# A mixture-of-experts stage with its attention contexts kept by half, its last experts split earlier, and its expert numbers packed in pairs

### What is the reference?

```python
logits = xt @ Wr.T + bias                       # xt: 1024 x 256, Wr: 16 x 256
topk_val, topk_idx = jax.lax.top_k(jax.nn.softmax(logits), 2)
w = topk_val / (topk_val.sum(-1, keepdims=True) + 1e-9)
y_e = (silu(xt @ Wg[e]) * (xt @ Wu[e])) @ Wd[e]  # only the two chosen e count
routed = sum_k w_k * y_{topk_idx_k}
shared = (silu(xt @ sWg) * (xt @ sWu)) @ sWd
x = x + tanh(g_ffn[1]) * (routed + shared)
```

### What was edited?

- `PT` is kept as `[128, 2 halves of the tokens, 8 head pairs, 512]`; the four first output tiles read the first half alone. The last group of experts is loaded after the fourth tile, its upper and lower parts are made before the second half of the layer norm is over, and the first half of `xnT1` is written before the outputs end. Other tiles of the stage are laid out anew (`xT` takes the memory of `N`).
- The lower part of the second half's transposes moves from POOL to DVE (`lower_part(3, 1, ...)`), in two pieces between the steps of the routing.
- On PE the router's first half moves ahead of the last transposes, the second half of the shared expert behind `slot_tokens`, its last products (`shared_down(2)` and `(3)`) into the first pair of the loop; the counts of the bridges change. `hidden_lower(1)` moves from POOL to DVE. Half of the shared expert's additions to `X` move into the loop.
- The one-hot rows are made by 16 operations with a scalar per partition on 16-bit numbers, in the place of 4 operations on two 32-bit tensors.
- The expert numbers of a pair are packed into one number; PE loads one register for a pair, and makes both addresses from it once.

Core of the diff (the same new layout of `PT` is also used by all that reads or writes it, left out here):

```diff
@@ -112,7 +112,9 @@
...
-        PT = split_at("PT", [P, HP, TOK], SPT, HP * TOK)
+        PT = split_at("PT", [P, 2, HP, HALF], SPT, HP * TOK)
@@ -139,14 +141,16 @@
...
-        (FX, FS, FH, FT, FG, FN, FD, FHT, FR) = columns(2 * TOK, TOK, TOK, 2 * TOK, XG * DM, DM * 2, DM * 2, 4 * DM)
-        FX, FS, FH, FT, FG, FN, FD, FHT, FR = (2 * (E1 + 1) * PACKF + w for w in (FX, FS, FH, FT, FG, FN, FD, FHT, FR))
+        FS, FH, FT, FN, FEND = (2 * (E1 + 1) * PACKF + w for w in columns(TOK, TOK, 2 * TOK, 2 * DM))
+        FX, FG, FD, FHT, FR = (SPT + HP * TOK + w for w in columns(2 * TOK, XG * DM, 2 * DM, 4 * DM))
+        assert FEND <= FX
...
-        xT = split_at("xT", [P, 2, 2 * DM], FT, TOK)
+        xT = [part[:].rearrange("p h d -> p (h d)")[:, 0:4 * DM].rearrange("p (i d) -> p i d", i=2) for part in N]
@@ -364,8 +371,9 @@
...
 load_experts(3)
+sp.wait_ge(at[1].o, NT // 2)
+load_experts(4)
 sp.wait_ge(at[1].o, NT)
-load_experts(4)
 sp.dma_start(table[:], tables).then_inc(sparse.table, 16)
@@ -529,17 +537,9 @@
...
                                 ALU.subtract).then_inc(s.h, 1)
-    for e in range(WGROUPS[0][1], WGROUPS[3][1]):
+    for e in range(WGROUPS[0][1], E1):
         expert_lower(e)
     hidden_lower(0)
-    for b in range(2):
-        pool.wait_ge(ln[3].hi, ln[3].before + 2 + b + 1)
-        tk = slice((4 + 2 * b) * P, (6 + 2 * b) * P)
-        nc.gpsimd.tensor_tensor(xs[1][:, :, tk], xnT1[:, :, tk], xs[0][:, :, tk].bitcast(F32),
-                                ALU.subtract).then_inc(ln[3].lo, 1)
-    for e in range(*WGROUPS[4]):
-        expert_lower(e)
     pool.wait_ge(s.table, 16)
@@ -551,8 +551,6 @@
...
-        if j == 3:
-            hidden_lower(1)
@@ -997,9 +997,11 @@
...
         last.then_inc(s.bt, 1)
-    def expert_of(i, b):
-        j = first_of(i) + b
-        return pe.value_load(eid[0:1, j:j + 1], min_val=0, max_val=E1 - 1)
+    def experts_of(i):
+        pair = pe.value_load(eid[0:1, i:i + 1], min_val=0, max_val=E1 * E1 - 1)
+        first, second = (pair & (E1 - 1)) * (2 * PACKF), (pair & (E1 * (E1 - 1))) * (2 * PACKF // E1)
+        return [first, second] if i else [second]
     flat_we = WE[:].rearrange("p e a c -> p (e a c)")
@@ -1011,8 +1013,8 @@
...
-            w_hi = flat_we[:, bass.ds(e * (2 * PACKF) + c * DM, DM)]
-            w_lo = flat_we[:, bass.ds(e * (2 * PACKF) + PACKF + c * DM, DM)]
+            w_hi = flat_we[:, bass.ds(e + c * DM, DM)]
+            w_lo = flat_we[:, bass.ds(e + PACKF + c * DM, DM)]
@@ -1045,42 +1047,43 @@
...
     shared_gate_up(0)
-    bridge(10, 5)
+    router(0)
+    bridge(3, 5)
     transpose_tiles(3, 1, (6, 7))
-    router(0)
     router(1).then_inc(s.routed_pe, 1)
-    bridge(8, 5)
+    bridge(15, 5)
+    ranks()
+    bridge(1, 2)
+    positions()
     pe.wait_ge(l.lo, l.before + 4)
+    shared_down(0)
+    shared_down(1)
+    slot_tokens()
     shared_gate_up(1)
-    ranks()
-    shared_down(0)
-    positions()
-    shared_down(1)
-    bridge(24, 2)
-    slot_tokens()
-    bridge(10, 2)
     pe.wait_ge(s.routed_dve, EXPERTS_OF)
-    of = {i: [expert_of(i, b) for b in range(width(i))] for i in range(2)}
-    shared_down(2)
-    shared_down(3)
+    of = {i: experts_of(i) for i in range(2)}
     pe.wait_ge(s.wlo, E1 + 1)
+    bridge(4, 2)
     block_transposes(0)
     block_transposes(1)
+    pe.wait_ge(s.hid, 2)
     for i in range(NPAIR):
-        if i < 2:
-            pe.wait_ge(s.x, 6 + 2 * i)
         for b in range(width(i)):
             block_gate_up(i, b, of[i][b])
-            if i + 2 < NPAIR:
-                of.setdefault(i + 2, []).append(expert_of(i + 2, b))
-                if width(i) == 1:
-                    of[i + 2].append(expert_of(i + 2, 1))
             if i and b == 0:
...
         if i + 2 < NPAIR:
+            of[i + 2] = experts_of(i + 2)
+        if i == 0:
+            shared_down(2)
+            shared_down(3)
+        if i + 2 < NPAIR:
             block_transposes(i + 2)
         if i:
+            if i < 3:
+                pe.wait_ge(s.x, (2, 8)[i - 1])
             block_down(i - 1, of.pop(i - 1))
@@ -1379,44 +1382,43 @@
...
         copy(yout[:, i % YB, 0:n], psum[6 + i % 2][:, 0:n]).then_inc(s.by, 1)
+    def whole(t, bank):
+        src = psum[bank][:].rearrange("p (c k) -> p c k", c=NCH)
+        copy(xnT1[:, :, t * P:(t + 2) * P], src).then_inc(s.whole, 1)
     for k in (2, 3):
...
             expert_upper(e)
-            if e == WGROUPS[2][1] - 1:
-                normalise(3, 0)
-                transposed_tiles(3, 0, (0, 1))
-    def whole(t, bank):
-        src = psum[bank][:].rearrange("p (c k) -> p c k", c=NCH)
-        copy(xnT1[:, :, t * P:(t + 2) * P], src).then_inc(s.whole, 1)
-    act.wait_ge(at[1].o, NT)
+    normalise(3, 0)
+    act.wait_ge(s.w[4], 16)
+    expert_upper(13)
+    transposed_tiles(3, 0, (0, 1))
+    act.wait_ge(at[1].o, NT // 2)
     for b in range(2):
...
         whole(2 * b, b)
+    expert_upper(14)
+    expert_upper(15)
     shared_gates(0)
...
         whole(4 + 2 * b, 6 + b)
+    hidden_upper(0)
     transposed_tiles(3, 1, (6, 7))
-    act.wait_ge(s.w[4], 16)
-    expert_upper(13)
     act.wait_ge(s.table, 16)
     copy(ones_bf[:], table[:, TONE:TONE + P])
+    copy(iota_bf[:], table[:, TIOTA:TIOTA + P])
     copy(before_bf[:], table[:, TU:TU + P]).then_inc(s.masks, 1)
-    hidden_upper(0)
-    expert_upper(14)
-    expert_upper(15)
-    shared_gates(1)
     act.wait_ge(s.routed_dve, SHIFTED)
...
                          scale=table[:, TTOK + NT:TTOK + NT + 1]).then_inc(s.btok_act, 1)
+    shared_gates(1)
     hidden_upper(1)
@@ -1818,11 +1819,14 @@
...
     V.tensor_tensor(mx[5][:], mx[1][:], mx[0][:], ALU.subtract).then_inc(s.routed_dve, 1)
+    lower_part(3, 1, (6, 7), [0])
     dve.wait_ge(s.routed_pe, RANKS)
...
                     ALU.mult).then_inc(s.routed_dve, 1)
+    lower_part(3, 1, (6, 7), [1])
     dve.wait_ge(s.routed_pe, POSITIONS)
@@ -1830,25 +1834,42 @@
...
     link(V.tensor_copy(pos[:], posf[:]))
+    V.tensor_scalar(offs[:], pos[:], P - 1, None, ALU.bitwise_and)
     link(V.tensor_scalar(blk[:], pos[:], 7, None, ALU.arith_shift_right))
...
                     ALU.is_equal).then_inc(s.routed_dve, 1)
-    link(V.tensor_scalar(offs[:], pos[:], P - 1, None, ALU.bitwise_and))
-    for q in range(4):
-        V.tensor_tensor(onehot[:, 4 * q:4 * q + 4, :],
-                        table[:, TIOTA:TIOTA + P].unsqueeze(1).to_broadcast([P, 4, P]),
-                        offs[:, 4 * q:4 * q + 4].unsqueeze(2).to_broadcast([P, 4, P]),
-                        ALU.is_equal).then_inc(s.onehot, 1)
-    shared_hidden(1)
+    link(V.tensor_copy(offsf[:], offs[:]))
+    dve.wait_ge(s.masks, 1)
+    for q in range(2 * NT):
+        op = V.tensor_scalar(onehot[:, q, :], iota_bf[:], offsf[:, q:q + 1], None, ALU.is_equal)
+        if q % 4 == 3:
+            op.then_inc(s.onehot, 1)
     dve.wait_ge(s.routed_pe, INDEX)
...
     link(V.tensor_tensor(ecmp[0:1], psum[4][0:1, E1:2 * E1].unsqueeze(1).to_broadcast([1, NCOL, E1]),
-                         table[0:1, TIOTA:TIOTA + NCOL].unsqueeze(2).to_broadcast([1, NCOL, E1]), ALU.is_le))
+                         table[0:1, TIOTA - 1:TIOTA - 1 + NCOL].unsqueeze(2).to_broadcast([1, NCOL, E1]),
+                         ALU.is_le))
     link(V.tensor_reduce(eidf[0:1, :], ecmp[0:1], AX, ALU.add))
-    V.tensor_scalar(eid[0:1, :], eidf[0:1, :], float(E1 - 1), None, ALU.min).then_inc(s.routed_dve, 1)
+    link(V.tensor_scalar(eidf[0:1, :], eidf[0:1, :], float(E1 - 1), None, ALU.min))
+    in_pairs = eidf[0:1, :].rearrange("p (i b) -> p b i", b=2)
+    V.scalar_tensor_tensor(eid[0:1, 0:NPAIR], in_pairs[:, 1], float(E1), in_pairs[:, 0], ALU.mult,
+                           ALU.add).then_inc(s.routed_dve, 1)
+    shared_hidden(1)
+    dve.wait_ge(s.hhi, 2)
+    V.tensor_tensor(hT1[1][:, HALF:2 * HALF], hid1[:, 1, :], hT1[0][:, HALF:2 * HALF].bitcast(F32),
+                    ALU.subtract).then_inc(s.h, 1)
+    def shared_add(t):
+        dve.wait_ge(s.d, t // 2 + 1)
+        V.scalar_tensor_tensor(X[:, t, :], psum[SHARED_OUT[t // 2]][:, (t % 2) * DM:(t % 2 + 1) * DM],
+                               tgate[:, 3:4], X[:, t, :], ALU.mult, ALU.add).then_inc(s.x, 1)
+    for t in range(4):
+        shared_add(t)
     dve.wait_ge(s.exp, 2)
@@ -1857,10 +1878,6 @@
...
-    for t in range(NT):
-        dve.wait_ge(s.d, t // 2 + 1)
-        V.scalar_tensor_tensor(X[:, t, :], psum[(6, 7, 0, 1)[t // 2]][:, (t % 2) * DM:(t % 2 + 1) * DM],
-                               tgate[:, 3:4], X[:, t, :], ALU.mult, ALU.add).then_inc(s.x, 1)
@@ -1892,6 +1909,9 @@
...
             rows_lower(i + 2)
+        if i == 0:
+            for t in range(4, NT):
+                shared_add(t)
     block_hidden_lower(NPAIR - 1)
```

26 lines of the change are left out of this document (15 added, 11 removed).

### Where does the old version spend its time?

One profiled execution on the slowest core, in us unless ns is written; L12 is line 12 of the kernel. 1 busy time (PEld: TensorE's weight loads), 2 busy tenths in 40 slices (PEclk: granted clock), 3 DMA queues, 4 the chain that ended last, 5 costly groups with the idle time before them and its releaser, 6 DMA issues.

```text
span 534.4 us, 9206 instructions
## 1 busy us (share of the span) xinstructions
PE 471.6 (88%) x3230; PEld 391.1 (73%) x3230; DVE 390.0 (73%) x830; ACT 196.2 (37%) x375; POOL 176.6 (33%) x153
## 2 busy tenths in 40 slices
PE   4499999999999999999999899999999887999700
PEld 4377668667666799888889788887799776888600
DVE  6997899889889766689678757768846785655423
ACT  2233322233142531334332356654823510555400
POOL 4825011101104000455550024441352537653064
PEclk9889999999999999999999999999899987999955
DMA  8302202201310300001100533412311403558244
GB/s 275 111 1 78 80 1 78 78 5 73 137 61 17 135 2 1 0 20 41 59 2 1 201 111 118 145 33 90 118 60 32 159 0 75 144 153 127 97 127 129
DMA packets 20287, 42.43 MB, mean 79 GB/s; under 512 B 3392, under 2 KB 10816, under 8 KB 20256
## 3 DMA queue, kind: packets, MB, share of 16 engines
q1 hardware_dynamic: 18000, 35.85, 20.0%
q0 software_dynamic: 2256, 6.16, 5.4%
HBM read 35.85 MB, written 6.16 MB: 79 GB/s over the span
## 4 chain that ended last, share of the span: by engine, by line
PE 65%; DVE 15%; issue 10%; POOL 7%; DMA 2%; ACT 1%; POOLq 0%; SPq 0%; DVEq 0%; ACTq 0%
PE ps L583 12%; PE ps L584 11%; PE ps L585 11%; PE ps L735 8%; PE ps L631 3%; POOL fg L566 2%; PE ps L683 2%; POOL probs L440 2%; PE ps L996 2%; PE ps L591 2%; PE ps L1016 1%; POOL experts_split L462 1%; PE ps L641 1%; PE ps L1017 1%; PE ps L604 1%
## 5 line engine op out<-in xcount | busy, mean ns | idle before, releaser
L440 POOL TENSOR_TENSOR probs<-probs,rowrec 128x512 f32<-128x512 f32 x28 | 28.6, 1044 | 160.4 <-DVE rowrec L1546 160.2
L1100 ACT ACTIVATE PT_hi<-ps 128x512 fp32r<-128x512 f32 (+1 forms) x64 | 34.9, 604 | 53.6 <-PE ps L641 52.6
L583 PE MATMUL ps<-xs_hi,A_hi 128*128 128x512 f32 x128 | 52.5, 410 | 1.5 <-DVE xs_lo L1499 1.5
L584 PE MATMUL ps<-xs_lo,A_hi 128*128 128x512 f32 x128 | 50.4, 394 | 0.0
L585 PE MATMUL ps<-xs_hi,A_lo 128*128 128x512 f32 x128 | 50.2, 392 | 0.0
L1508 DVE TENSOR_TENSOR PT_lo<-ps,PT_hi 128x512 fp32r<-128x512 f32 (+1 forms) x64 | 40.4, 683 | 6.0 <-ACT PT_hi L1100 5.5
L462 POOL TENSOR_TENSOR experts_split<-experts_raw,experts_split 128x768 fp32r<-128x768 f32 (+1 forms) x16 | 29.3, 1844 | 29.0 <-ACT experts_split L1100 29.0
L583 PE MATMUL ps<-N_hi,PT_hi 128*128 128x256 f32 x128 | 36.4, 284 | 0.0
L558 POOL DMA_INDIRECT xg<-xn_rows,idx x31 | 29.5, 951 | 20.8 <-PE ps L996 10.0
L584 PE MATMUL ps<-N_lo,PT_hi 128*128 128x256 f32 x128 | 36.1, 282 | 0.0
L585 PE MATMUL ps<-N_hi,PT_lo 128*128 128x256 f32 x128 | 35.9, 281 | 0.0
(11 more groups left out here) (223 smaller groups left out, 1333.2 us busy)
## 6 DMA issues: line engine op xcount, KB each, us to landing
W<-attn SPq DMA_DIRECT2D x8, 704.0 KB, 4.2
W<-attn SPq DMA_DIRECT2D x8, 672.0 KB, 4.4
W<-attn SPq DMA_DIRECT2D x16, 320.0 KB, 4.4
y_rows<-yout SPq DMA_DIRECT2D x15, 256.0 KB, 3.1
WF<-ffn SPq DMA_DIRECT2D x8, 384.0 KB, 4.3
experts_raw<-ffn SPq DMA_DIRECT2D x2, 1536.0 KB, 7.1
experts_raw<-ffn SPq DMA_DIRECT2D x2, 1152.0 KB, 5.9
X<-x SPq DMA_DIRECT2D x4, 256.0 KB, 5.1
```

Of the source, the lines that this page charges most:

```text
L440: nc.gpsimd.tensor_tensor(part, part, rowrec[:, 4 * h:4 * h + 4, :].unsqueeze(3).to_broadcast([P, 4, 2, L]), ALU.mult).then_inc(s.p, 1)
L583: nc.tensor.matmul(dst, lhs[0], rhs[0], start=start, stop=False)
L584: nc.tensor.matmul(dst, lhs[0], rhs[1], start=False, stop=False)
L1100: return nc.scalar.activation(dst, src, ACT.Copy)
```

### How long did it take before?

| | before |
|---|---|
| time, median of 3 runs | 537.19 us (536.71 to 537.55) |
| the profiled execution's own time | 536.2 us |
| its span in the profile | 534.4 us |
| busy: PE, PEld, DVE, ACT, POOL | 471.6, 391.1, 390.0, 196.2, 176.6 us |
| granted TensorE clock, mean | 0.953 |

### Faster or slower?

The kernel now needs 1.1% less time.

| | before | after |
|---|---|---|
| median of 4 runs each | 536.95 us (535.86 to 537.55) | 530.64 us (529.39 to 532.13) |
| ratio, 95% interval | | 0.9886 (0.9855 to 0.9916) |
| profiled execution, span | 536.2, 534.4 | 532.13, 530.3 |
| busy: PE, PEld, DVE, ACT, POOL | in the table above | 469.5, 390.8, 385.2, 197.5, 172.4 |
| granted clock, mean | 0.953 | 0.939 |

The forecast was 530.3, with a range of 525.5 to 535.0. The change is faster, and its interval lies clear of no change. Here are the span and the chain of the page after, to be read beside the earlier trace rows. PE has two points less, DVE one more.

A forecast was written before the change was run, and what follows sets the result against it. PE was 65% of the chain, so the prediction sought places where PE isn't the one waited for. Nine steps sum to -6.85: 536.2 becomes 529.35, plus 1.0 for the median gives 530.3 us, range 525.5 to 535.0.

The forecast's parts named there:

- step 1: Last experts' lower parts ahead of the layer norm's second half: POOL holds the norm's small DVE operations, +1.2 us.
- step 2: Half of the router ahead of the last transposes: shorter way from transposes to `la`, -1.4 us.
- step 3: Choice of experts on DVE: with nothing left on POOL, its 13 operations take 4.2 us, not 10.2; -6.0 us.
- step 4: DVE during routing: two pieces of `xs_lo` and a reordered `offs`, partly covered by waits for PE, +0.35 us.
- step 5: One-hot rows on DVE by 16 operations at 0.2 us, plus two holds by POOL's `btok`: +1.15 us.
- step 6: No bridges on PE ahead of the one-hot products, twelve of 16 done under DVE's work: -2.2 us.
- step 7: From `idx` to the first block's product: 11.1 us instead of 9.75, with shared-expert products at 1.2 GHz; +1.35 us.
- step 8: `shared_down(2)`, `(3)` and four additions moved into the first pair of the loop: +3.1 us.
- step 9: Loop over pairs: one register load for a pair saves 0.4 us each over 11 pairs, -4.4 us.
- Rival A: Loop over pairs keeps its pace, saving 1.5 us or less there: 533.2 to 534.7 us, chance 0.17.
- The layout of `PT`: Layout of `PT` and other tiles changes no instruction's shape: priced at nothing, 0.5 us either way.
- rival B: More is won: PE holds 2.4 GHz into the loop, or the norm isn't held; 525 to 527.5 us, chance 0.2.

The follow-up runs named there:

- experiment 5: Changed kernel, with POOL making the lower parts of experts 14 and 15 only after the first piece of the norm's second half; 529.24 us, ratio 0.987.
- experiment 9: Changed kernel, with the last expert group loaded after the eighth tile and its upper and lower parts made late as before; 530.84 us, ratio 0.9899.
- experiment 10: Changed kernel, with upper parts of experts 14 and 15 made on ACT right behind 13, ahead of `xs_hi`; 526.74 us, ratio 0.9845.
- experiment 4: Changed kernel, with one-hot rows made by 4 operations on 512 numbers instead of 16 on 128 with a scalar; 529.93 us, ratio 0.9894.
- experiment 6: Changed kernel, with 7 bridges instead of 15 behind the router's second half; 529.99 us, ratio 0.989.
- experiment 8: Changed kernel, with the first two pairs' row lower parts ahead of the four additions, and the `cw` operations behind the loop; 527.06 us, ratio 0.9856.
- experiment 11: Changed kernel, with expert 14 and 15 upper parts ahead of `xs_hi` and row lower parts ahead of the additions and `cw`; 523.93 us, ratio 0.9772.
- experiment 3: Changed kernel, with the packing alone undone: one register load for each block, expert numbers unpacked; 535.64 us, ratio 0.998.
- experiment 2: Kernel before, with the new layout of `PT` alone; 538.17 us, ratio 1.0029.

### Why was the prediction right, step by step?

The time was forecast as 530.3 and is 530.64. The mechanisms of most steps came out, but that the sum is so close is luck, as the end of this section shows. By its own steps:

- **1, forecast +1.2:** measured +1.25 (17.4 to 18.65), by the hold that it named. Experiments 5, 9 and 10, without it, have 17.4.
- **2, -1.4:** this step failed, with +0.67. The order was right: with a full clock it is 3.35, 1.5 less than before. But the step left out that its own hold leaves PE idle for 1.08 us ahead of the transposes. The clock fell in that wait, and that cost 2.1 us.
- **3, -6.0:** -6.0 (10.19 to 4.17). Experiment 9 puts 4.2 of it down to the three lower parts. The other 1.8 (10.19 to 8.34) isn't isolated by a run, but rows of the profile before show where it lies: ahead of the three parts POOL made `xs_lo`, and operations of the choice took 1.24 and 0.91 there in place of 0.29.

```profile
422.04 2.58 POOL L539 TENSOR_TENSOR xs_lo<-xnT,xs_hi 128x512 fp32r<-128x512 f32 x2
422.27 1.24 DVE L1806 SCALAR_TENSOR_TENSOR lb<-lb,table 128x128 f32<-128x128 f32 x1
423.86 0.91 DVE L1808 TENSOR_TENSOR mk<-table,mx 128x128 f32<-128x128 f32 x1
```

- **The price of steps 1 to 3.** The held norm, the low clock and the late ranks come with the three parts' new place. Together they are 4.25 in experiment 9, so they ate the 4.2 whole.
- **4, +0.35:** nothing (from `over` to the one-hot rows 3.36 before, 3.37 after). The waits for PE cover the pieces.
- **5, +1.15:** +0.2. The two holds are there, but each operation follows the one before by 0.16, not 0.2, and a hold adds 0.4 to an operation, not 0.64 (experiment 4). The estimate of 0.09 from the Trainium skill (VectorE: DVE Perf Modes, The TRN2 errata) was too low: one takes 0.24.
- **6, -2.2:** -2.1.
- **Not among the steps:** +1.1 from the mask to `over`. 15 bridges at 1.2 GHz take 5.83 us and stand ahead of the ranks (experiment 6).
- **7, +1.35:** +1.2. Its 12 products at 0.43 each ran as forecast, and PE then waited for the row of additions and small operations ahead of `N_lo` that the step had counted. Nothing forced that order: experiments 8 and 11 take 2.7 and 3.9 off.
- **8, +3.1:** +2.65. The packing may have helped here too: with a load for each block (experiment 3) the same stretch has 11.78, 4.45 more than before, but with a low clock that lasted longer.
- **9, -4.4:** -3.8 for 11 pairs. Experiment 3 gives 0.38 for a pair, of the 0.47 of a load with its arithmetic. Rival A is out: nearly all of the load lay on the queue's path.
- **The layout of `PT`, 0:** no row shows a cost, but one of up to 3.1 us isn't excluded (experiment 2).

The sum by the profile is -4.9, not -6.85. What the steps left out or made too good (2.1 in step 2, 1.1 of the ranks, 0.6 in step 9) is 3.8, and what they priced too high (steps 4, 5, 7 and 8) is 1.9 in the other direction. The rest of the agreement lies in which executions are compared. The medians differ by 6.3, the two profiled executions by 4.1, since the profiled one was 0.75 below the median before and 1.5 above it after. The interval of the ratio (0.84 to 1.45%, 4.5 to 7.8 us) has room for both -4.9 and -6.85. It is also wider than the 1.1 us that the prediction took for what a measurement tells. So the forecast's half of a microsecond is luck, its mechanisms mostly aren't. Of rival B's cases, the one in which the norm isn't held was there to be had: experiment 10 is it. By its stretches it is worth 4.5 us, more than the 1.2 to 2 forecast, since the clock and the ranks come with it; its medians alone show 0.9 to 2.2.
